# Gate scores of a routed recurrent block: the gate as stationary operand on four 32-column tiles of the PE array

### Which function is being tuned?

```python
xn = layernorm(x)                                   # (4, 2048, 512), fp32
h_t = h_(t-1) * A + xn_t                            # along the sequence
s = einsum('sbd,do->bso', hs, BC)
scores = einsum('bsh,eh->bse', xn, gate_w)          # gate_w: (8, 512)
chosen = argmax(scores, axis=-1)
g = silu(xn + expert_w[chosen] @ xn)                # one of 8 experts, 512 x 512
out = x + s * g
```

### What does the change do?

Before, the scores of a tile of 128 tokens were four products with the turned tokens (128 x 128) as the stationary operand and the eight gate columns as the moving one, added up in PSUM. Now each 128-channel chunk of the gate, padded with zeros to 32 columns, is stationary on a 32-column tile of the PE array of its own, and the 256 tokens of the group move through it: four products, whose results stand on partitions 0, 32, 64 and 96 of `part_ps`, one partial sum each (`score_parts`). ScalarE copies them to SBUF (`copy_parts`), TensorE turns them in two transposes (`scores`), and VectorE adds the four partial sums (a new `tensor_reduce`) before it takes the largest. TensorE's order within a group becomes high products, score parts, low products, the two transposes, ranks. `copy_parts` stands between the two normalisations in ScalarE's order. The semaphore counts of `gate_step` go from four to five a group, and `gate_col` is filled with zeros at the start.

```diff
     PAD = 16
     ROW = D + O + PAD
     LINE = 16
+    COLS = P // CH
     TROWS = E * TOKENS // P + 8
     FILL = 640
     PLANNED = -(-TILES // 16) * 16
...
         w_lo = sb("w_lo", [P, BLOCKS, D], F32R)
         bc_hi = sb("bc_hi", [P, CH, O], F32R)
         bc_lo = sb("bc_lo", [P, CH, O], F32R)
-        gate_col = sb("gate_col", [P, CH, E], F32)
+        gate_col = sb("gate_col", [P, CH, COLS], F32)
         a_col = sb("a_col", [P, CH], F32)
 
         split = sb("split", [P, 2, 2, CH * GT], F32R)
...
         ones_f = sb("ones_f", [P, E], F32)
         warm = sb("warm", [P, 1], F32)
         e_row = sb("e_row", [1, TILES], I32)
+        score_sb = sb("score_sb", [P, GT], F32)
+        score = sb("score", [P, TPG, E], F32)
         prio = sb("prio", [P, TPG, E], F32)
         e_base = sb("e_base", [P, TPG, E], BF16)
         token_id = sb("token_id", [P, 2, TPG, LINE], I32)
...
         ps_gate = bank("ps_gate")
         ps_w = bank("ps_w")
         xt_ps = ps_xt[:, :, :].rearrange("p a b -> p (a b)").rearrange("p (c n) -> p c n", c=CH)
-        score_ps = ps_gate[:, 0, 0:TPG * E].rearrange("p (t e) -> p t e", t=TPG)
-        rank_ps = ps_gate[:, 0, 32:32 + TPG * E].rearrange("p (t e) -> p t e", t=TPG)
-        gate_ps = ps_gate[:, 0, 64:64 + CH * E].rearrange("p (c e) -> p c e", c=CH)
-        count_ps = ps_gate[:, 0, 96:96 + E]
-        slot_ps = ps_gate[:, 0, 128:128 + P]
+        USED = (CH - 1) * COLS + E
+        turned_ps = ps_gate[:, 0, 0:TPG * P].rearrange("p (t q) -> p t q", t=TPG)
+        score_ps = ps_gate[:, 0, 0:TPG * P].rearrange("p (t k e) -> p t k e", t=TPG, k=CH)[:, :, :, 0:E]
+        rank_ps = ps_gate[:, 0, USED:USED + TPG * E].rearrange("p (t e) -> p t e", t=TPG)
+        gate_ps = ps_gate[:, 0, P:P + CH * E].rearrange("p (c e) -> p c e", c=CH)
+        count_ps = ps_gate[:, 0, P + USED:P + USED + E]
+        part_ps = ps_gate[:, 0, TPG * P:TPG * P + GT]
+        slot_ps = ps_gate[:, 0, TPG * P:TPG * P + P]
+        assert USED + TPG * E <= P
         w_ps = ps_w[:, 0, :]
         w_turned = w_ps.rearrange("p (k q) -> p k q", k=CH)
         x2_ps = [ps_xt[:, v, :] for v in range(2)]
...
 
             nc.gpsimd.iota(token_id[:, :, :, :], [[GT, 2], [P, TPG], [0, LINE]], base=-2 * GT,
                            channel_multiplier=1).then_inc(const_ready, 1)
-            pool.wait_ge(const_ready, 11)
+            nc.gpsimd.memset(gate_col[:, :, :], 0.0).then_inc(const_ready, 1)
+            pool.wait_ge(const_ready, 12)
             nc.gpsimd.affine_select(out=ident[:, :], in_=ident[:, :], compare_op=ALU.not_equal, fill=1.0,
                                     base=0, pattern=[[-1, P]], channel_multiplier=1).then_inc(const_ready, 1)
             nc.gpsimd.affine_select(out=before[:, :], in_=before[:, :], compare_op=ALU.is_gt, fill=0.0,
                                     base=0, pattern=[[1, P]], channel_multiplier=-1).then_inc(const_ready, 1)
-            pool.wait_ge(const_ready, 13)
+            pool.wait_ge(const_ready, 14)
 
             def add_identity(it, c):
 
...
             def copy_tail(it, c):
 
                 act.wait_ge(xt_done, 4 * it + c + 1)
-                wait(act, score_done, 4 * it + c)
+                wait(act, part_done, 4 * it + c)
                 nc.scalar.copy(xnt[:, CH // 2:], xt_ps[:, CH // 2:]).then_inc(xnt_tail, 1)
 
             def copy_head(it, c):
                 act.wait_ge(scan_done, CH * (4 * it + c) + CH // 2)
                 nc.scalar.copy(xnt[:, :CH // 2], xt_ps[:, :CH // 2]).then_inc(xnt_head, 1)
+
+            def copy_parts(it, c):
+                act.wait_ge(part_done, 4 * it + c + 1)
+                wait(act, score_done, 4 * it + c)
+                nc.scalar.copy(score_sb[:, :], part_ps).then_inc(part_copied, 1)
 
             def high_part(it, c):
                 act.wait_ge(scan_done, CH * (4 * it + c + 1))
...
                     act.wait_ge(s_done, TPG * (4 * it + c) + t + 1)
                     nc.scalar.copy(s_out[:, v, t, 0:O], ps_s[:, 2 * v + t, :]).then_inc(s_taken, 1)
 
-            act.wait_ge(const_ready, 13)
+            act.wait_ge(const_ready, 14)
 
             nc.scalar.activation(warm[:, :], eps_col[:, 0:1], ACT.Sqrt).then_inc(root_loaded, 1)
             root(0, 0)
             act.wait_ge(gate_turned, 1)
-            nc.scalar.copy(gate_col[:, :, :], gate_ps).then_inc(gate_ready, 1)
+            nc.scalar.copy(gate_col[:, :, 0:E], gate_ps).then_inc(gate_ready, 1)
             normalise(0, 0, 0)
             normalise(0, 0, 1)
             root(0, 1)
...
             act.wait_ge(bc_loaded, 16)
             nc.scalar.copy(bc_hi[:, :CH - 1], bc_raw[:, :CH - 1]).then_inc(bc_hi_done, 1)
             high_part(0, 0)
+            copy_parts(0, 0)
             normalise(0, 1, 0)
             normalise(0, 1, 1)
 
...
                     root(0, 2)
                 if left >= 2:
                     normalise(it, c + 2, 0)
+                if left >= 1:
+                    copy_parts(it, c + 1)
                 if left >= 2:
                     normalise(it, c + 2, 1)
                 if left >= 3:
...
                     dve.wait_ge(rank_done, n + 1)
                     nc.vector.tensor_tensor(placed[:, :, :], rank_ps, onehot[:, c % 2], ALU.mult).then_inc(gate_step, 1)
                 else:
-                    dve.wait_ge(gate_step, 4 * n + 4)
+                    dve.wait_ge(gate_step, 5 * n + 5)
                     wait(dve, id_stored[c % 2], 32 * (rounds(U, it, c, 2) - 1))
                     with nc.allow_low_precision(reason="one whole number below 2**24 and zeros: the sum is exact"):
                         nc.vector.tensor_reduce(slot_id[:, u], placed[:, :, :], AX.X, ALU.add).then_inc(slot_ready, 1)
...
                 dve.wait_ge(score_done, n + 1)
                 if behind:
                     place(it, c - 1, 0)
-                nc.vector.tensor_reduce(top[:, :], score_ps, AX.X, ALU.max).then_inc(gate_step, 1)
+                nc.vector.tensor_reduce(score[:, :, :], score_ps.rearrange("p t k e -> p t e k"), AX.X,
+                                        ALU.add).then_inc(gate_step, 1)
                 if behind:
                     place(it, c - 1, 1)
+                dve.wait_ge(gate_step, 5 * n + 1)
+                nc.vector.tensor_reduce(top[:, :], score[:, :, :], AX.X, ALU.max).then_inc(gate_step, 1)
                 if ahead:
                     deviation(it, c + 2, 1)
-                dve.wait_ge(gate_step, 4 * n + 1)
+                dve.wait_ge(gate_step, 5 * n + 2)
                 for t in range(TPG):
-                    last = nc.vector.scalar_tensor_tensor(ranked[:, t], score_ps[:, t], top[:, t:t + 1],
+                    last = nc.vector.scalar_tensor_tensor(ranked[:, t], score[:, t], top[:, t:t + 1],
                                                           prio[:, t], ALU.is_equal, ALU.mult)
                 last.then_inc(gate_step, 1)
                 if ahead:
                     deviation(it, c + 2, 2)
-                dve.wait_ge(gate_step, 4 * n + 2)
+                dve.wait_ge(gate_step, 5 * n + 3)
                 nc.vector.tensor_reduce(first[:, :], ranked[:, :, :], AX.X, ALU.max).then_inc(gate_step, 1)
                 if ahead:
                     deviation(it, c + 2, 3)
-                dve.wait_ge(gate_step, 4 * n + 3)
+                dve.wait_ge(gate_step, 5 * n + 4)
                 wait(dve, rank_done, n - 1)
                 wait(dve, seen_ready, n - 1)
                 for t in range(TPG):
...
                                                    x_sb[:, c % XR, t, k * P:(k + 1) * P], ident[:, :])
                 last.then_inc(xt_done, 1)
 
-            def scores(it, c):
+            def score_parts(it, c):
 
                 pe.wait_ge(xnt_tail, 4 * it + c + 1)
                 pe.wait_ge(xnt_head, 4 * it + c + 1)
                 wait(pe, slot_ready, 4 * it + c - 1)
                 wait(pe, onehot_ready, 4 * it + c)
+                for k in range(CH):
+                    last = nc.tensor.matmul(part_ps[k * COLS:(k + 1) * COLS], gate_col[:, k], xnt[:, k],
+                                            start=True, stop=True)
+                last.then_inc(part_done, 1)
+
+            def scores(it, c):
+
+                pe.wait_ge(part_copied, 4 * it + c + 1)
                 for t in range(TPG):
-                    for k in range(CH):
-                        last = nc.tensor.matmul(score_ps[:, t], xnt[:, k, t * P:(t + 1) * P], gate_col[:, k],
-                                                start=(k == 0), stop=(k == CH - 1))
+                    last = nc.tensor.transpose(turned_ps[:, t, 0:USED], score_sb[0:USED, t * P:(t + 1) * P],
+                                               ident[0:USED, 0:USED])
                 last.then_inc(score_done, 1)
 
             def ranks(it, c):
...
             turn_x(0, 0)
             keep_warm(ps_s[:, 3], 28)
             pe.wait_ge(gate_ready, 1)
+            score_parts(0, 0)
             scores(0, 0)
```

(11 more changed lines are left out.)

### What did one profiled run look like?

The page is one execution under the profiler, slowest core; times in us unless marked ns, Lnnn a source line. Parts: engine busy times, 40 slices in busy tenths (PEclk is TensorE's granted clock), DMA queues, the critical chain, the costliest instruction groups (busy, mean ns, idle before and its releaser), DMA issues. The chain is left out here.

```text
span 569.0 us, 11962 instructions
## 1 busy us (share of the span) xinstructions
PE 540.4 (95%) x3088; PEld 454.5 (80%) x3089; DVE 394.8 (69%) x1004; ACT 266.7 (47%) x604; POOL 317.5 (56%) x357
## 2 busy tenths in 40 slices
PE   7879999999999999999997799999999899999993
PEld 7768888888888888888886688888877688887782
DVE  5877767777677776777643277777775678776773
ACT  5446656566565565655632133434333343333341
POOL 3455565665656656556572256665666466656652
PEclk9998999999999999999998799999999899999998
DMA  8886675765756657567433547777757576757620
GB/s 280 330 286 189 208 244 179 236 194 201 248 183 226 207 196 251 180 217 221 164 110 95 215 144 242 228 245 231 230 190 230 192 216 224 236 190 228 220 96 16
DMA packets 51577, 116.90 MB, mean 205 GB/s; under 512 B 7306, under 2 KB 8330, under 8 KB 51476
## 3 DMA queue, kind: packets, MB, share of 16 engines
q1 hardware_dynamic: 33504, 64.58, 34.4%
q0 software_dynamic: 18048, 52.02, 28.9%
HBM read 66.27 MB, written 57.48 MB: 217 GB/s over the span
## 5 line engine op out<-in xcount | busy, mean ns | idle before, releaser
L1009 PE MATMUL ps_s<-w_hi,split 128*128 x284 | 119.5, 421 | 6.0 <-DVE split L833 4.5
L473 POOL DMA_INDIRECT out_dram<-work,tok_out x71 | 73.3, 1033 | 82.6 <-issue 38.1
L1010 PE MATMUL ps_s<-w_lo,split 128*128 x284 | 114.0, 401 | 0.0
L1011 PE MATMUL ps_s<-w_hi,split 128*128 x284 | 113.7, 400 | 0.0
L599 ACT ACTIVATE ps_s<-ps_s 128x512 f32<-128x512 f32 x71 | 41.3, 582 | 142.8 <-PE ps_s L1011 73.9
L382 POOL TENSOR_TENSOR split<-work,split 128x1024 fp32r<-128x1024 f32 x32 | 76.2, 2380 | 52.3 <-ACT split L526 52.3
L925 PE MATMUL ps_s<-bc_hi,split 128*128 128x512 f32 x256 | 103.8, 405 | 0.0
L926 PE MATMUL ps_s<-bc_lo,split 128*128 128x512 f32 x256 | 101.2, 395 | 0.0
L663 DVE TENSOR_TENSOR_SCAN work<-a_col,work,ps_xt 128x256 f32<-128x256 f32 x112 | 74.5, 727 | 32.7 <-PE ps_xt L879 18.0
L460 POOL DMA_INDIRECT work<-token_rows,tok_in x65 | 67.0, 1031 | 22.9 <-issue 21.5
L833 DVE TENSOR_TENSOR split<-ps_xt,split 128x512 fp32r<-128x512 f32 x71 | 48.9, 689 | 43.2 <-ACT split L594 40.9
(11 more groups left out here) (102 smaller groups left out, 822.7 us busy)
## 6 DMA issues: line engine op xcount, KB each, us to landing
token_rows<-work SPq DMA_DIRECT2D x31, 528.0 KB, 3.2
work<-in_L_attn_inputs_dram SPq DMA_DIRECT2D x31, 512.0 KB
token_rows<-work SPq DMA_DIRECT2D x29, 512.0 KB
work<-in_L_ffn_expert_w_dram SPq DMA_DIRECT2D x32, 256.0 KB
slot_table<-work SPq DMA_DIRECT2D x1, 4160.0 KB, 18.0
token_rows<-in_L_attn_inputs_dram SPq DMA_DIRECT2D x3, 512.0 KB, 6.3
out_dram<-work,tok_out POOLq DMA_INDIRECT x71
work<-token_rows,tok_in POOLq DMA_INDIRECT x65
```

The source lines that it names most:

```text
L473: nc.gpsimd.indirect_dma_start(out=out_flat, out_offset=bass.IndirectOffsetOnAxis(ap=tok_out[:, u], axis=0), in_=o_sb[:, u], in_offset=Non ...
L1009: nc.tensor.matmul(z_ps[v], hi, wh, start=(k == 0), stop=False)
L1010: nc.tensor.matmul(z_ps[v], hi, wl, start=False, stop=False)
L1011: last = nc.tensor.matmul(z_ps[v], lo, wh, start=False, stop=(k == CH - 1))
```

### How fast was the old version?

| what | value |
|---|---|
| median of three runs | 566.3 us (564.86 to 569.18) |
| the profiled execution, its own time | 570.75 us |
| its span | 569.0 us |
| mean granted TensorE clock | 0.981 of full |
| TensorE matmul busy | 540.4 us (95%) |
| VectorE busy | 394.8 us (69%) |
| GpSimd busy | 317.5 us (56%) |
| ScalarE busy | 266.7 us (47%) |
| stretch 32 to 290 us: PE / DVE / ACT / POOL busy | 256.24 / 188.07 / 155.13 / 151.19 us |
| stretch 330 to 569 us: PE / DVE / ACT / POOL busy | 225.78 / 170.61 / 86.79 / 140.32 us |

### Faster or slower?

New time over old: 0.975, so faster.

The change made the kernel faster: 554.1 us against 567.6 us, medians of runs on the same chip; the ratio is 0.975, with a 95% interval of 0.970 to 0.980. Both profiled executions, of 570.75 and 559.3 us, were slow ones, which the ratio leaves out (the median of 554.1 us counts the second), so the parts of their spans are read as parts, not as the median.

The account below looks back on a forecast made before the run. It took TensorE to bound the first stage at 8.83 us a group, with a second loop close; a period of 8.3 us saves 0.5 us in each of 31 groups, some 16 us, giving 550 us, range 538 to 573 us.

Parts of the forecast that it names:

- what bounds the stage: First stage: TensorE is the bound at 8.83 us a group, so shortening its work shortens the stage until another loop takes over.
- eight passes with overlap: New score products on TensorE: 0.3 to 0.6 us a group if the four column tiles run side by side.
- The way to the other side: Four tiles one after the other at half rate: 1.70 us become 2.1 + 0.26, about 575 us; slower by over 1%: 0.18.
- the second loop: First stage, scan to root to end of route: 7.4 us, with the added copy and reduction 8.1 us a group.
- half an overlap: Only neighbouring column tiles overlap: eight score passes take about 1.1 us, giving a period of 8.5 us.
- 31 equal groups: First stage: 0.5 us saved in each of 31 groups, some 16 us; the second stage untouched.

### Why was the prediction right, and where it missed?

**The main cause of the gain is that the four tiles work side by side.** The kernel fell from 567.6 to 554.1 us because TensorE, which bounds the first stage, has less to do there: the eight score passes take 0.57 us a group on four tiles, where the sixteen old ones took 1.70 us. With all four products put on one tile, and everything else left as it is, the eight passes take 1.85 us, the period of a group goes from 8.01 to 9.30 us, and the kernel takes 586.4 us, 3.6% more than before the change. With two tiles it is 0.99 us, 8.43 us and 563.6 us. The Trainium skill's page "TensorEngine Tiling (Array Packing)", in its section on key properties, says that different tiles can load weights and multiply in parallel; the 0.57 us against 1.85 us agree.

**Right: what bounds the stage and what overlaps.** The prediction said that TensorE sets the period of 8.83 us, and that eight passes with overlap would take 0.3 to 0.6 us. The steady period fell by 0.81 us, and the pieces account for it to within some hundredths: 1.70 us go, 0.57 and 0.18 us come, and the first score pass starts 0.10 us later behind the last high product than before. The passes themselves were priced a little high, from rows that include the tail of the last pass: 0.27 us for one of 512 columns, which follow each other every 0.23 us, and 0.26 us for the two transposes, which take 0.18. The order is no cause: with the old scores moved behind the low products and nothing else changed, the time was 1.002 of before (0.998 to 1.005).

**The way to the other side was named rightly and priced wrongly.** The prediction's strongest rival was that the tiles run one after the other, with 2.1 + 0.26 us a group in place of 1.70, and an end at about 575 us. The kernel with all four products on one tile is that case and came to 586.4 us. The passes took 1.85 us and the period grew by 0.47 us, from 8.83 to 9.30; the prediction's own terms make 0.66 us a group, and in 31 groups 20 us, so its 575 us was too low by its own sum. That run also has the wait at VectorE's jump told below, 4.3 us in two of its periods.

**Missed: the second loop does not set the period, and half an overlap was allowed for.** The prediction put the loop from scan to scan (VectorE, ScalarE and back) at 8.1 us, above TensorE's own work, and took 8.3 us, between that and the 8.5 us of tiles that overlap by half, which gave 0.5 us a group. TensorE's period is 8.01 us, with no gap between 204.60 and 212.61 us. From one scan to the next it is 7.93 us (201.42 to 209.35), with 0.18 us in it in which VectorE waits for TensorE. The two are nearly tied; the loop took the new copy (0.38 us) and reduction (0.21 us) and still fitted. So the steady saving was under-sized: 0.81 us a group where 0.5 was forecast, and in the 31 groups that the sum charged 25 us where 16 were forecast.

**Missed: what is given back at the ends and at the jump.** The sum charged 31 equal groups and nothing else. In the two profiled executions some 12 us stand against the 25 us, 0.6 us of it in two longer periods soon after the start and the rest in three places:

- The start, 3.9 us: the scores of the fifth group, due 3.3 us earlier, start 0.6 us later than before. ScalarE's copy of the partial sums stands behind a normalisation, and in the first groups that one waits for a deviation or for a store. TensorE waited 3.15 and 2.52 us for the copy. With the copy moved ahead there, both waits went, but 4.78 us of others took their place; 1.9 us of the start came back. The rest is not shown to be the copy's: with the old scores moved behind the low products, and no copy, the fifth group started later still, at 56.95 us in the one execution profiled.
- The jump of VectorE's loop, 5.6 us. One more reduction a group and its waits made the loop's body 328 instructions long instead of 289, by count of the built program. At the jump back VectorE stood idle for 4.84 us with no releaser, and TensorE for 4.01 us; TensorE then worked at a mean granted clock of 0.57 of full from 163 to 167 us. Moved by 100 instructions the same loop shows 0.53 us of idle time and no gap on TensorE. In the kernel before the change, six tiny fills a group, placed so that the loop ended where it ends now, made VectorE idle for 5.70 us. So the wait depends on where the loop stands in the instruction stream, not on the scores. What it waits for is a fetch of instructions, as far as the traces tell: two packets of instructions arrive by DMA in this idle stretch in the changed kernel, in its variants with one tile, two tiles and an earlier copy, and in the old kernel with the fills, and none near the jump in the old kernel, in the old kernel with its scores moved, and in the changed kernel with its loop moved. The second packet starts near 158.0 us in the changed kernel and the scan at 160.89; what fills the time between is not shown. The Trainium skill's page "Runtime: NRT & Kernel Launch" says, under instruction fetch mechanics, that a jump to a target outside the window of two pages of instructions that an engine holds has to wait for a fetch. The two runs, with 4.84 us gone in one and 5.70 us come in the other, agree with that.
- The end of the stage, 2.0 us. The scores of the last group now come behind the low products, and TensorE waits 1.75 us for the one-hot rows. The old scores in the new order show such a wait too, of 1.42 us.

**How the misses met.** The steady saving was larger than forecast, and the costs at the start, the jump and the end, some 12 us, were not forecast; together they leave about 13 us, near the measured difference of 13.5 and the forecast 16. The closeness of the total is in part a balance of two errors. The second stage, in which nothing was changed, took 1.75 us longer in the profiled execution after the change than in the one before; over the profiled executions of eight kernels with the same second stage it took 244.9 to 260.7 us, so this difference is no effect of the change that can be seen.

### What carries over to other kernels?

Where a product has few output columns and many tokens, the narrow operand can be made stationary on column tiles of its own: here four tiles ran the same passes in 0.57 us that took 1.85 us on one, and without that overlap the form lost. Count what a shorter steady period has to pay at both ends: work moved later in a group is exposed in the first groups, where its helper engine still waits for something else, and in the last, where nothing is left to hide it. When a change adds instructions to a loop on an engine with little slack, look in the trace for idle time without a releaser at the jump back, and in the view of the DMA queues for packets of instructions within it; whether they appear can depend on where the loop stands. And compare stages, not totals, where an unchanged stage varies by more than the effect.

### What did the runs show of the hardware that was not expected?

At the jump back of its loop VectorE stood idle for 3.6 to 5.7 us in the changed kernel, in its variants with one tile, two tiles and an earlier copy, and in the old kernel with six fills a group. It was about half a microsecond in the changed kernel with the loop moved by 100 instructions and in the old kernel with the scores moved. Two packets of instructions arrived by DMA in each of the five long waits and none near the two short ones. The loss did not end with the gap. After TensorE had idled for 4.01 us, the eight low products took 3.50 us instead of 2.13, with the granted clock at 0.57 of full speed, a mean between the two levels of 1.2 and 2.4 GHz. The line is from the view of stretches (busy us of each engine with its count, the granted clock, the DMA share, GB/s) of the changed kernel:

```profile
163.00:167.00 4.00, 4.00 (x16) 2.77 (x17) 2.74 (x7) 3.77 (x7) 1.93 (x1) 0.57 0.51 147
```

With all four products on one 32-column tile, a plain fp32 pass over 256 columns took 0.23 us in a row, as long as the step from one fp32r pass over 512 columns to the next in the same trace. On one, two and four tiles alike the first of these passes started 0.10 us later behind the last high product than a pass on the whole array had (0.33 us against 0.23). And 100 semaphore increments ahead of VectorE's first work, which nothing waits for, put that work off by 7 us (10.56 us instead of 3.49).
